# Pair-attention recommender kernel: the side turn moved inside a step, softmax scaling on ScalarE, and another head

## What was changed

Five things at once. The side turn stands after half A of its step instead of before it. The multiplication of the softmax weights by 100/total moves from VectorE (four operations) to ScalarE, in four pieces over two steps, and the factor 100 goes into a weight of the tower. The next tile's field 32 is transposed within a side turn and copied by VectorE, where it had its own place in the scores' bank and a ScalarE copy. The first block has its wrapped columns written mostly by ScalarE, its last two transposes stand after the first half A, and the index is made in three pieces. The warm-up is 16 matmuls, and 4 after each of the first two transposes, for 40 ahead of them.

```diff
-    WARM_UP = 40
+    WARM_UP, WARM_BETWEEN = 16, 4
...
         for s in range(SETS):
+            turns.append(("A", s))
             if s == 2:
                 turns.append(("S", 0))
             if s % BSETS == 0 and s > 0:
                 turns.append(("S", s // BSETS))
-            turns += [("A", s), ("B", s)]
+            turns.append(("B", s))
...
             def side_sums(m):
-                n = side_final(m)
+                n, T, at = side_final(m), side_last(m), slot("S", m)
                 if n is not None:
-                    at = slot("S", m)
                     final(n, main_psum[:, at + 1:at + 3, :])
+                if T is not None:
+                    dve.wait_ge(last_filled, T + 1)
+                    wait(dve, fields_copied, SIDE_COPIES * (TBLOCKS * (T - 1) - 1))
+                    nc.vector.tensor_copy(last_t[:, T % 2, :], main_psum[:, at + 1, 2 * MOVING:2 * MOVING + P]).then_inc(
+                        last_copied, 1)
...
-            def softmax_norm(T):
+            def softmax_scale(T):
                 dve.wait_ge(exp_done, T + 1)
-                nc.vector.reciprocal(total[:, 1:2], total[:, 0:1]).then_inc(scale_step, 1)
...
-                    nc.vector.tensor_scalar(to, source, scale, None, ALU.mult).then_inc(normed_ready, 1)
+                wait(dve, normed_ready, NORM_OPS * T)
+                nc.vector.reciprocal(total[:, 1:2], total[:, 0:1]).then_inc(scale_ready, 1)
...
             for e in range(0, SETS, 2):
...
                 if e + 2 < SETS:
                     product(e + 2)
-                m = side_before(e)
+                m = side_within(e)
                 if m is not None:
                     side_sums(m)
                 if e + 3 < SETS:
                     product(e + 3)
...
+            def normalize(T, part):
+                act.wait_ge(scale_ready, T + 1)
+                wait(act, weights_turned, T)
+                to, source = norm_parts[part]
+                nc.scalar.activation(to, source, ACT.Copy, scale=total[:, 1:2]).then_inc(normed_ready, 1)
...
-                m = side_before(e)
+                relu("A", e)
+                if e == 0:
+                    copy_first(BSETS - 1)
+                m = side_within(e)
                 if m is not None:
                     copy_side(m)
-                relu("A", e)
-                if e + 2 < SETS:
+                if t == 2 and T >= 1:
+                    for part in (1, 2, 3):
+                        normalize(T - 1, part)
+                if 0 < e < SETS - 2:
                     make_high(e + 2)
...
-                if last_tile(e) is not None:
-                    copy_last(last_tile(e), scores_psum[:, 1, 0:P])
+                if t == 0 and T >= 1:
+                    normalize(T - 1, 0)
...
             for e in range(0, SETS, 2):
-                m = side_before(e)
+                main_a(e)
+                if e == 0:
+                    transpose_first(2)
+                    transpose_first(3)
+                m = side_within(e)
                 if m is not None:
                     side(m)
-                main_a(e)
                 if e > 0:
                     score(e - 2)
                     score(e - 1)
                 main_b(e)
                 main_a(e + 1)
-                if last_tile(e) is not None:
-                    wait(pe, exp_done, e // TSETS)
-                    transpose_last(last_tile(e), scores_psum[:, 1, 0:P])
                 main_b(e + 1)
```

More of the change, by code:

```diff
@@ L44, in dlrm_tower_kernel @@
     WHOLE = 2
-    WARM_UP = 40
+    WARM_UP, WARM_BETWEEN = 16, 4
+    FIRST_INDEX = 16
+    LAST_TURN = 4
     FINAL_LAG = 10
@@ L89, in dlrm_tower_kernel @@
         neg_max = sb("neg_max", [P, 2])
-        total = sb("total", [P, 3])
+        total = sb("total", [P, 2])
         result = sb("result", [P, LANE])
@@ L136, in dlrm_tower_kernel @@
         exp_done = sem("exp_done")
-        scale_step = sem("scale_step")
+        scale_ready = sem("scale_ready")
         normed_ready = sem("normed_ready")
@@ L150, in dlrm_tower_kernel @@
         NORM_OPS = 4
+        square = weights[:, 0:FIELDS * WRAPPED].rearrange("p (i j) -> p i j", j=WRAPPED)
+        low_rows = SHIFTS + 1
+        norm_parts = [(normed[:, 0:low_rows, :], square[:, 0:low_rows, 0:KEPT]),
+                      (normed[:, low_rows:KEPT, SHIFTS:KEPT], square[:, low_rows:KEPT, SHIFTS:KEPT]),
+                      (normed[:, low_rows:FIELDS, 0:SHIFTS], square[:, low_rows:FIELDS, FIELDS:WRAPPED]),
+                      (normed[:, KEPT, SHIFTS:KEPT], square[:, SHIFTS:KEPT, KEPT])]
         turns = []
         for s in range(SETS):
+            turns.append(("A", s))
             if s == 2:
@@ L167, in side_block, with side_last, side_within @@
             return m + 1 if m + 1 < BLOCKS else None
-        def last_tile(e):
-            return e // TSETS + 1 if e % TSETS == 0 and e // TSETS + 1 < TILES else None
+        def side_last(m):
+            return m // TBLOCKS + 1 if m % TBLOCKS == LAST_TURN and m // TBLOCKS + 1 < TILES else None
         def side_final(m):
             return m - FINAL_LAG if m >= FINAL_LAG else None
-        def side_before(s):
+        def side_within(s):
             return 0 if s == 2 else (s // BSETS if s % BSETS == 0 and s > 0 else None)
@@ L283, in _ @@
             gather_block(1)
-            gather_last(1)
             pool.wait_ge(ident_zeroed, 2)
             pool.wait_ge(gnn_loaded, 16)
+            pool.wait_ge(index_ready, 3)
             set_columns(0)
@@ L298, in _ @@
                 set_columns(n)
-                if n % TBLOCKS == 2 and T + 2 < TILES:
-                    gather_last(T + 2)
+                if n % TBLOCKS == 2 and T + 1 < TILES:
+                    gather_last(T + 1)
                 if n + GATHER_AHEAD < BLOCKS:
@@ L305, in _, with wrap_first @@
         def _(dve):
-            def wrap_first(v):
-                to = fields[:, 0, GROUPS * v:GROUPS * (v + 1), :]
+            def wrap_first():
+                to = fields[:, 0, 0:GROUPS, :]
                 dve.wait_ge(last_copied, 1)
-                nc.vector.tensor_copy(to[:, :, KEPT:FIELDS], last_t[:, 0, GROUPS * v:GROUPS * (v + 1)].rearrange(
+                nc.vector.tensor_copy(to[:, :, KEPT:FIELDS], last_t[:, 0, 0:GROUPS].rearrange(
                     "p (g o) -> p g o", o=1)).then_inc(first_wrapped, 1)
-                dve.wait_ge(first_copied, v + 1)
+                dve.wait_ge(first_copied, 1)
                 nc.vector.tensor_copy(to[:, :, FIELDS:WRAPPED], to[:, :, 0:SHIFTS]).then_inc(first_wrapped, 1)
@@ L316, in product @@
                 if n == 0:
-                    dve.wait_ge(first_copied, v + 1)
-                    dve.wait_ge(first_wrapped, 2 * (v + 1))
+                    dve.wait_ge(first_copied, 1 + SIDE_COPIES * v)
+                    dve.wait_ge(first_wrapped, 2)
                 else:
@@ L360, in side_sums @@
             def side_sums(m):
-                n = side_final(m)
+                n, T, at = side_final(m), side_last(m), slot("S", m)
                 if n is not None:
-                    at = slot("S", m)
                     final(n, main_psum[:, at + 1:at + 3, :])
-            square = weights[:, 0:FIELDS * WRAPPED].rearrange("p (i j) -> p i j", j=WRAPPED)
+                if T is not None:
[3 more added lines that the diff above has]
+                        last_copied, 1)
             def softmax_max(T):
@@ L401, in _ @@
                                     base[:, 1:2].to_broadcast([P, TILES]), ALU.add).then_inc(index_ready, 1)
-            nc.vector.tensor_tensor(index[:, TILES:TILES + SETS], ids_raw[:, TILES:TILES + SETS],
-                                    base[:, 0:1].to_broadcast([P, SETS]), ALU.add).then_inc(index_ready, 1)
+            for part in (slice(TILES, TILES + FIRST_INDEX), slice(TILES + FIRST_INDEX, TILES + SETS)):
+                nc.vector.tensor_tensor(index[:, part], ids_raw[:, part],
+                                        base[:, 0:1].to_broadcast([P, part.stop - part.start]), ALU.add).then_inc(
+                                            index_ready, 1)
             dve.wait_ge(consts_loaded, 32)
@@ L408, in _ @@
                                     ALU.subtract).then_inc(attn_w_split, 1)
-            wrap_first(0)
+            wrap_first()
             product(0)
-            wrap_first(1)
             product(1)
-            wrap_first(2)
-            wrap_first(3)
             for e in range(0, SETS, 2):
@@ L425, in _ @@
                     softmax_max(T - 1)
-                if e + 1 >= WHOLE:
+                if e + 1 >= WHOLE and e > 2:
                     remainder(e + 1)
@@ L429, in _ @@
                     remainder(e + 2)
+                if e == 0:
+                    remainder(3)
                 if t == 0 and T >= 1:
-                    softmax_norm(T - 1)
+                    softmax_scale(T - 1)
                 if t == 2 and T >= 1:
@@ L436, in _ @@
```

(56 more changed lines are left out.)

## The computation

```python
e = jnp.stack([tbl_0[ids[:, 0]], ..., tbl_32[ids[:, 32]]], axis=1)      # 1024 x 33 x 128
row, col = np.triu_indices(33, k=1)                                     # 528 pairs
inner = e[:, row] * e[:, col]
fm = jax.nn.relu(jnp.einsum('bpd,ad->bpa', inner, attn_W) + attn_b)
scores = jnp.einsum('ba,bpa->bp', gnn_feature, fm)
attn = jax.nn.softmax(scores, axis=1)
attn_output = jnp.einsum('bp,bpd->bd', attn, inner) * 100.0
h = jnp.concatenate([gnn_feature, attn_output, gnn_feature], axis=1)
h = jnp.maximum(h @ W_top1 + b_top1, 0.0)
h = jnp.maximum(h @ W_top2 + b_top2, 0.0)
y = h @ W_top3
```

## Baseline

| what | value |
|---|---|
| time, median of 3 (lowest to highest) | 1255.76 us (1255.63 to 1255.87) |
| profiled execution: its own time, its span | 1254.24 us, 1252.4 us |
| TensorE matmul busy | 1224.8 us, 98% of the span |
| VectorE busy | 1110.7 us, 89% |
| ScalarE busy | 1010.8 us, 81% |
| GpSimd busy | 448.9 us, 36% |
| granted TensorE clock | 9 tenths or more in all 40 slices |
| chain that ended last | TensorE 84%, VectorE 11%, ScalarE 3%, issue 2% |

### Profiler output for the unedited kernel

How to read it: one execution, slowest core, us unless ns; L and a number is a source line. 1 busy time by engine, 2 the same in 40 slices (tenths; PEclk the granted TensorE clock), 3 DMA queues, 4 the chain that set the end, 5 groups by cost and what they waited for, 6 DMA issues and landing times.

```text
span 1252.4 us, 22399 instructions
## 1 busy us (share of the span) xinstructions
PE 1224.8 (98%) x9156; PEld 916.1 (73%) x9156; DVE 1110.7 (89%) x726; ACT 1010.8 (81%) x1062; POOL 448.9 (36%) x400
## 2 busy tenths in 40 slices
PE   7999999999999999999999999999999999999999
PEld 6677767777777776777777777777767777677766
DVE  4888899999999999899999999999999999999963
ACT  3788789887898888888888878888888888888762
POOL 7755432323433334332442332532332332331000
PEclk9999999999999999999999999999999999999999
DMA  3100000000000000000000000000000000000000
GB/s 97 26 18 16 14 16 12 18 13 14 18 15 15 18 14 16 18 14 14 18 16 13 18 17 11 20 16 12 18 15 12 19 18 12 16 18 10 1 1 1
DMA packets 10638, 20.79 MB, mean 17 GB/s; under 512 B 5029, under 2 KB 5802, under 8 KB 10538
## 3 DMA queue, kind: packets, MB, share of 16 engines
q0 software_dynamic: 8448, 17.32, 5.5%
q1 hardware_dynamic: 1946, 2.05, 0.6%
q10 hardware_dynamic: 144, 0.00, 0.0%
HBM read 19.34 MB, written 0.00 MB: 15 GB/s over the span
## 4 chain that ended last, share of the span: by engine, by line
PE 84%; DVE 11%; ACT 3%; issue 2%; DVEq 0%; POOL 0%; ACTq 0%; POOLq 0%
PE main_psum L602 21%; PE scores_psum L638 16%; PE main_psum L592 14%; PE main_psum L594 12%; PE main_psum L593 12%; DVE x L338 6%; PE main_psum L655 3%; DVE low L345 3%; PE main_psum L726 2%; PE main_psum L669 2%; ACT fm L468 1%; DVE normed_t L396 1%; ACT high L476 1%; PE main_psum L677 1%; DVE neg_max L370 0%
## 5 line engine op out<-in xcount | busy, mean ns | idle before, releaser
L468 ACT ACTIVATE fm<-main_psum,attn_bias 128x1056 f32<-128x1056 f32 x512 | 584.4, 1142 | 190.7 <-PE main_psum L594 185.6
L338 DVE TENSOR_TENSOR x<-fields 128x2112 f32<-128x2112 f32 (+1 forms) x257 | 602.1, 2346 | 78.5 <-PE main_psum L594 38.8
L242 POOL DMA_INDIRECT emb<-table,index x256 | 375.4, 1466 | 625.5 <-PE main_psum L655 564.5
L592 PE MATMUL main_psum<-high,attn_w_high 128*128 128x352 f32 x1016 | 409.3, 403 | 11.2 <-DVE low L345 10.6
L345 DVE TENSOR_TENSOR low<-x,high 128x1408 fp32r<-128x1408 f32 x254 | 400.7, 1619 | 3.9 <-ACT high L476 3.6
L602 PE MATMUL main_psum<-x,attn_w 128*128 128x352 f32 x1028 | 357.7, 470 | 9.3 <-ACT fm L468 7.5
L476 ACT ACTIVATE high<-x 128x1408 fp32r<-128x1408 f32 x254 | 348.4, 1372 | 4.6 <-DVE x L338 4.6
L594 PE MATMUL main_psum<-low,attn_w_high 128*128 128x352 f32 x1016 | 328.4, 323 | 0.0
L593 PE MATMUL main_psum<-high,attn_w_low 128*128 128x352 f32 x1016 | 327.5, 322 | 0.0
L592 PEld LDWEIGHTS main_psum<-high,attn_w_high 128*128 128x128 f32 x1016 | 191.1, 188 | 105.7 <-ACT fm L468 28.4
L638 PE MATMUL scores_psum<-fm,gnn_col 128*32 128x264 f32 x4096 | 254.4, 389 | 0.0
(11 more groups left out here) (60 smaller groups left out, 330.8 us busy)
## 6 DMA issues: line engine op xcount, KB each, us to landing
emb<-table,index POOLq DMA_INDIRECT x256, 2.9
w<-w_top SPq DMA_DIRECT2D x1, 768.0 KB, 4.5
gnn<-gnn_t SPq DMA_DIRECT2D x1, 512.0 KB, 3.5
w<-w_top SPq DMA_DIRECT2D x1, 512.0 KB, 5.4
weighted<-ids_cols SPq DMA_DIRECT2D x1, 132.0 KB, 2.3
last_emb<-table,index POOLq DMA_INDIRECT x8, 4.1
attn_w<-attn_w_t SPq DMA_DIRECT2D x1, 64.0 KB, 2.0
out<-result SPq DMA_DIRECT2D x4, 0.9 KB
```

The lines of the kernel that those rows point to most:

```text
L242: nc.gpsimd.indirect_dma_start(out=emb[:, n % EMB_RING, v, :], out_offset=None, in_=table, in_offset=bass.IndirectOffsetOnAxis(ap=index[:, ...
L338: nc.vector.tensor_tensor(to.rearrange("p (g k i) -> p g k i", g=rows, k=SHIFTS), left, right, ALU.mult).then_inc(product_ready, 1)
L468: nc.scalar.activation(fm[:, s % FM_RING, HALF * part:HALF * (part + 1)].rearrange("p (c n) -> p c n", c=3), main_psum[:, at:at + 3, 0:CHU ...
L592: nc.tensor.matmul(to, attn_w_high[:, :], h, start=True, stop=False)
```

## On the chip

The kernel now needs 1.5% more time.

| what | before | changed |
|---|---|---|
| time, median (lowest to highest) | 1255.7 us (1255.21 to 1255.87, 4 runs) | 1274.31 us (1274.22 to 1274.4, 4 runs) |
| ratio of the changed to the one before | 1 | 1.0149, 95% interval 1.0131 to 1.0166 |
| profiled execution: its own time, its span | 1254.24 us, 1252.4 us | 1274.4 us, 1272.6 us |

The changed kernel is 18.6 us slower. (The profiled execution of the kernel before was its fastest, so the two spans differ by more, 20.2 us.) The page of the changed kernel: busy time, share of the span, instructions.

What follows compares the result with a forecast made beforehand. TensorE was taken to bound the sets; 1255.8 less 7.5 (relu waits) and 4 (head), plus 47 (stalls) and 3 (tile boundaries), gave 1294 us, 8 times in 10 between 1275 and 1304 us.

Steps and rivals of the forecast that it cites:

- the sum: Whole kernel: 1255.8 - 7.5 - 4 + 47 + 3 = 1294 us.
- The stall: In each of the 54 blocks with side sums TensorE waits some 0.9 us for VectorE's late remainder: 47 us lost.
- The tile boundaries: Scaling taken off VectorE repairs only one block per tile; later maxima and exponentials take that back: 3 us added.
- The head: Warm-up of 40 matmuls loses 24 in front, but the gathers then set the start: 4 us won.
- The early blocks: In ten blocks whose side turn has no attention output yet, TensorE's wait for the relu goes: 7.5 us won.
- The way to the other side: VectorE catches up elsewhere, no stall arises, only gains remain: about 1244 us; faster by over 0.2% given 0.11.

## Looking back

### Why the time rose, and half as much as predicted

**What bounds it, and the main cause.** The prediction said that the kernel is bound by TensorE and that moving the side turn behind half A makes a new stall: VectorE's list has the side sums (its work on the attention output of the side turn) between its two products, the sums must wait for the side turn, and TensorE then waits for the remainder that stands behind the second product. That is what happened, and it is the main cause of the 18.6 us. In the changed kernel TensorE waited 39.2 us for remainders, in 55 waits, for 10.6 us in 15 before. With nothing changed but the second product set ahead of the side sums in VectorE's list, those waits fell to 4.5 us in 7 and the time from 1274.3 to 1228.4 us; ScalarE's list and the side turn's place stayed as they were. With only the side turn moved in the kernel before, the time rose from 1255.5 to 1289.4 us.

**The step that failed is the sum, in three of its terms, all in the same direction.** Predicted were 38 us of loss; measured were 18.6.

- *The stall, predicted as 47 us (0.87 us in each of 54 blocks) with no allowance for waits that were there already.* It measured 41 us. Inside a tile a block took 18.3 to 18.4 us before and 19.1 to 19.3 after, about 0.8 us more, near the 0.9 forecast. But the second block of a softmax tile (8 blocks) already took 19.5 us before, with a wait of 0.79 us for a remainder at that very point, and took 19.1 after. With the side turn put back ahead of half A and the rest of the change kept it took 19.09 us, and the changed kernel's 19.14: the new stall took the place of the old one there and cost nothing. In the first block of a tile it cost more than forecast, 1.13 us, as the softmax maximum stands ahead of the remainder there. Between the changed kernel and that one the 54 blocks with sums differ by 41 us (33.2 us behind at set 252, where the changed kernel had been 7.6 us ahead at set 36), 0.76 us a block.
- *The tile boundaries, predicted as 3 us lost.* The prediction had the scaling taken off VectorE repair little, and later maxima take it back. The rest of the change wins there: with the side turn put back, the first two blocks of a tile took 19.09 us each for 19.58 and 19.52 before, 0.9 us a tile, and from set 36 to set 252 this kernel won 6.0 us. Putting the scaling alone back on VectorE in the changed kernel cost 3.7 us. A term of +3 should have been about -6: with 9 us this is the largest miss of the three. Which part of the change gives the 2 us or so beyond the scaling wasn't tried.
- *The head, predicted as 4 us won.* The first scores of sets 2 and 3 started 7.7 us earlier. Of that, 4.1 us are the first product, at 9.16 for 13.29 us; that is the size of the term predicted, from the shorter warm-up alone. The other 3.6 us arose after it: 0.9 us by the end of the first four products, which now run without a gap, and 2.8 us behind them, where VectorE's next product waited 4.04 us for the embeddings of the next block before and 0.65 us in the changed kernel. How the 7.7 us divide between the parts of the new head wasn't tried.

**The early blocks**, predicted as 7.5 us won through the relu that TensorE no longer waits for, won 8.1 us from set 4 to set 36: seven blocks fell from 18.31 to 17.36 us, and the eighth, at the first tile boundary, from 19.58 to 17.95. The mechanism was right, and that the number came near is partly luck: of the 7.5 us listed only 5.8 (8 waits) lie in these blocks. A wait listed as 0.72 us went with 0.95 us of block, and 0.5 us of the eighth block's gain is the rest of the change (19.58 to 19.08 with the turn put back).

Together, in the profiled executions and against the kernel before: -7.7 us by set 4, -8.1 from there to set 36, +34.8 from set 36 to set 252, +1.2 behind it, which makes the 20.2 us between the two spans.

**The way to the other side** that the prediction named, VectorE catching up so that no stall arises (1244 us), didn't come about by itself: VectorE had its slack before the side turn's end, 115.5 us of idle time ahead of the sums, and a list that is worked off in order can't use it. Set in the other order, the same work did: 1228.4 us.

### What to carry to other kernels

When work is moved on the bounding engine, look through every other engine's list for what waits on it, and at what stands behind that wait: the operation that suffers may have nothing to do with the work moved. Reckon the time from the moved event to the next need on both engines, and then move the consumer in its list together with the producer. A new stall at the point where a block already waits for the same engine isn't added to that wait (19.14 for 19.09 us here), while one ahead of more work can cost more than elsewhere (1.13 for 0.8 us); sum block by block, by kind of block, and not as one price times the number of blocks.

### What the runs showed of the hardware

GpSimd's copy of 128x16 elements into `gnn_col` had a median of 732 ns before and 730 ns with the side turn put back, but 1468 ns in the changed kernel and in the one with the product first. The instruction is the same; what differs is when it meets VectorE's operations. Six traces hold 384 of these copies. The 22 that began under neither a product nor a remainder took 0.20 to 0.33 us. The other 362 all ended within 0.25 us of the end of the product or remainder under which they began (median 0.07 us after it): a copy that began 0.9 us into a remainder of 1.6 us took 0.73 us, one that began 0.9 us into a product of 2.35 us took 1.47 us. So its length is the rest of VectorE's operation: the copy ends when that does. The Trainium skill, "GPSIMD Engine Reference", says in its section "Specifications" that GpSimd's SBUF interfaces are shared with VectorE, with contention when a VectorE instruction has two SBUF inputs, as product and remainder have; these traces agree. Spans of GpSimd are rough in the profile, and no run took the overlap away on purpose. No cost of it shows: the fastest kernel has the slow copies.

TensorE's granted clock was 1.00 from 60 to 1240 us in all six kernels. In the head, with the side turn moved alone, it was 0.50, the level of 1.2 GHz, from 37.00 to 42.60 us, behind a wait of 3.76 us; the twelve matmuls at its start stood 0.29 us apart, for 0.16 us in the kernel before.
